# Values of two groups in parts, thirty idle products at the start, and new orders of the engines' programs

## The diff under test

`values` of group 0 is split: `early_v@0` does the first three of its four token tiles (12 of its 20 products), and `values.1@0` does the rest, with other steps between. For group 7 `early_v@7` does the first two of the three token tiles of `values.0@7`. `heat` issues products of the identity with itself, 22 before the first transpose of x and 8 before the second; they go to a PSUM bank that is not yet in use. The lists of all five engines are put in another order: among others `turn_v@0` moves ahead of `project.Q0@1`, `warm.3` moves behind `project.Q3@1`, and the gate and up weights are loaded in another order, two of the gate's earlier.

```diff
+V_EARLY = {0: 3, 7: 2}
...
-load_x.0 load_x.1 load_scales load_x.2 load_x.3 load.KV@0 load.Q@0 load.Q@1 load.KV@1 load_rope load.KV@2 load_mask
-load.Q@3 load.Q@2 load.KV@3 load.O@0 load.Q@4 load_own load.KV@5 load.KV@4 load.O@1 load.Q@5 load.O@2 load.Q@6
-load.O@3 load.KV@6 load_up.0 load.Q@7 load.KV@7 load.O@5 load.O@4 load_gate.0 load_gate.1 load_gate.2 load_up.2
-load.O@6 load_gate.3 load_up.1 load_up.3 load.O@7 load_wide load_down store"""
+load_x.0 load_x.1 load_scales load_x.2 load_x.3 load.KV@0 load.Q@0 load.Q@1 load.KV@1 load_mask load_rope load.KV@2
+load.Q@3 load.Q@2 load.KV@3 load.O@0 load_own load.Q@4 load.Q@5 load.KV@4 load.KV@5 load.O@1 load_gate.0 load.KV@6
+load.Q@6 load_gate.1 load.O@2 load_gate.3 load.O@3 load.Q@7 load.KV@7 load_gate.2 load.O@5 load.O@4 load_up.0
+load_up.3 load.O@6 load_up.1 load.O@7 load_wide load_up.2 load_down store"""
...
-turn_x.0 turn_x.1 turn_x.2 turn_x.3 begin.0 begin.1 begin.2 begin.3 project.Q0@0 project.Q1@0 project.Q2@0
-project.Q3@0 project.V0@0 project.V1@0 project.V2@0 project.V3@0 project.K0@1 project.K1@1 project.K2@1 project.K3@1
-project.Q0@1 project.Q1@1 warm.10 project.Q2@1 warm.3 project.Q3@1 turn_v@0 project.V0@1 project.V1@1 project.V2@1
-scores.0@0 scores.1@0 project.V3@1 project.K0@2 scores.2@0 project.K1@2 turn.0@0 project.K2@2 scores.3@0 project.K3@2
...
-turn.1@6 project.V3@7 turn.2@6 turn.3@6 out.0@5 values.1@6 out.1@5 turn_v@7 out.2@5 scores.0@7 scores.1@7 scores.2@7
-out.3@5 turn.0@7 turn_o.1@6 scores.3@7 turn.1@7 turn.2@7 values.0@7 turn.3@7 out.0@6 turn_o.0@7 out.1@6 values.1@7
-out.2@6 turn_o.1@7 out.3@6 out.0@7 out.1@7 out.2@7 out.3@7 y.mean y.turn fill.6 unit.0 unit.1 unit.2 unit.3 unit.4
...
+heat.22 turn_x.0 heat.8 turn_x.1 begin.0 turn_x.2 turn_x.3 begin.1 begin.2 begin.3 project.Q0@0 project.Q1@0
+project.Q2@0 project.Q3@0 project.V0@0 project.V1@0 project.V2@0 project.V3@0 project.K0@1 project.K1@1 project.K2@1
+project.K3@1 turn_v@0 project.Q0@1 project.Q1@1 warm.10 project.Q2@1 project.Q3@1 warm.3 project.V0@1 project.V1@1
+project.V2@1 scores.0@0 scores.1@0 project.V3@1 project.K0@2 project.K1@2 project.K2@2 turn.0@0 turn.1@0 project.K3@2
+scores.2@0 project.Q0@2 scores.3@0 project.Q1@2 project.Q2@2 turn.2@0 project.Q3@2 project.V0@2 early_v@0 turn_v@1
+project.V1@2 turn.3@0 scores.0@1 scores.1@1 project.V2@2 project.V3@2 scores.2@1 project.K0@3 values.1@0 project.K1@3
+project.K2@3 scores.3@1 project.K3@3 project.Q0@3 turn.0@1 turn.1@1 turn_o.1@0 project.Q1@3 project.Q2@3 scores.0@2
...
+turn_o.1@6 scores.2@7 turn.0@7 turn.1@7 scores.3@7 early_v@7 turn.2@7 out.0@6 out.1@6 values.0@7 turn.3@7 out.2@6
+turn_o.0@7 values.1@7 turn_o.1@7 out.3@6 out.0@7 out.1@7 out.2@7 out.3@7 y.mean y.turn fill.6 unit.0 unit.1 unit.2
...
-            def values(g, half):
-                i, first, end, dst = pv_part(g, half)
-                pe.wait_ge(pt_copied, turn_of(g, end - 1) + 1)
+            def early_v(g):
+                early = V_EARLY[g]
+                pe.wait_ge(pt_copied, turn_of(g, early - 1) + 1)
                 after(pe, o_lo_set, g)
-                if i == 0:
+                if g == 0:
                     wait_first(6)
-                if i == NKV:
-                    pe.wait_ge(s_masked, TT * NKV)
+                tokens_of(g, 0, early, o_bank)
+
+            def tokens_of(g, first, end, dst):
                 for u in range(first, end):
                     for t in range(u + 1):
                         last = nc.tensor.matmul(dst[:, u * HD:(u + 1) * HD], pt[:, t, u], v_sb[:, t], start=t == 0,
                                                 stop=t == u)
-                last.then_inc(pv_done, 1)
+                return last
+
+            def values(g, half):
+                i, first, end, dst = pv_part(g, half)
+                pe.wait_ge(pt_copied, turn_of(g, end - 1) + 1)
+                if first == 0 and g in V_EARLY:
+                    first = V_EARLY[g]
+                elif first == 0:
+                    after(pe, o_lo_set, g)
+                    if i == 0:
+                        wait_first(6)
+                if i == NKV:
+                    pe.wait_ge(s_masked, TT * NKV)
+                tokens_of(g, first, end, dst).then_inc(pv_done, 1)
 
...
+            def heat(times):
+                pe.wait_ge(ident_set, 1)
+                both = ident[:].bitcast(BF16)
+                for _ in range(times):
+                    nc.tensor.matmul(pt_bank[1][:, 0:2 * P], both[:, 0:P], both, start=True, stop=True)
```

More of the change, by code:

```diff
@@ L84 @@
+load.Q@3 load.Q@2 load.KV@3 load.O@0 load_own load.Q@4 load.Q@5 load.KV@4 load.KV@5 load.O@1 load_gate.0 load.KV@6
+load.Q@6 load_gate.1 load.O@2 load_gate.3 load.O@3 load.Q@7 load.KV@7 load_gate.2 load.O@5 load.O@4 load_up.0
+load_up.3 load.O@6 load_up.1 load.O@7 load_wide load_up.2 load_down store"""
 POOL_STEPS = """
-norm_x.2 convert.Q@0 convert.Q@1 convert.KV@1 sine@0 set_mask convert.KV@2 add_pairs@1 convert.Q@3 convert.Q@2 sine@1
-add_pairs@2 convert.KV@3 cosine@2 sine@2 rope_sum@2 convert.Q@4 add_pairs@3 convert.KV@4 cosine@3 sine@3 rope_sum@3
@@ L87 @@
[L87 to L90, removed]
-ACT_STEPS = """
-root.0 root.1 root.2 xt_hi.0 root.3 convert.KV@0 xt_hi.1 xt_hi.2 xt_hi.3 scaled.K0@0 scaled.Q0@0 scaled.Q2@0
-scaled.V0@0 scaled.K0@1 swap@0 scaled.Q0@1 scaled.Q2@1 scaled.V0@1 copy_v@0 table.Exp exp.0@0 exp.1@0 scaled.K0@2
@@ L94 @@
[L94 to L103, removed]
@@ L104 @@
-out_hi.1@6 copy_pt.1@7 copy_pt.2@7 exp.3@7 copy_pt.3@7 out_hi.0@7 out_hi.1@7 split_hi.4 split_hi.3 z_hi.0 z_hi.1
-y.keep z_hi.2 z_hi.3 table.Sqrt split_hi.6 y.root table.Silu silu.0 split_hi.5 silu.1 silu.2 h_hi.0 split_hi.7
-split_hi.8 h_hi.1 split_hi.9 split_hi.10 h_hi.2 split_hi.11 silu.3 h_hi.3"""
+norm_x.2 convert.Q@0 convert.Q@1 convert.KV@1 sine@0 set_mask convert.KV@2 convert.Q@3 add_pairs@1 convert.Q@2
+convert.KV@3 sine@1 add_pairs@2 cosine@2 sine@2 rope_sum@2 convert.KV@4 convert.Q@4 add_pairs@3 cosine@3 sine@3
@@ new lines @@
+rope_sum@3 split_hi.0 convert.KV@5 convert.Q@5 add_pairs@4 convert.Q@6 cosine@4 sine@4 convert.KV@6 rope_sum@4
+convert.O@2 add_pairs@5 convert.O@3 cosine@5 sine@5 rope_sum@5 convert.Q@7 convert.KV@7 add_pairs@6 cosine@6 sine@6
+rope_sum@6 convert.O@4 convert.O@5 split_lo.0 add_pairs@7 cosine@7 sine@7 rope_sum@7 set_mean convert.O@6 convert.O@7
+widen split_hi.1 split_lo.1"""
+ACT_STEPS = """
+root.0 root.1 xt_hi.0 root.2 root.3 convert.KV@0 xt_hi.1 xt_hi.2 xt_hi.3 scaled.K0@0 scaled.Q0@0 scaled.Q2@0
@@ new lines @@
+scaled.V0@0 scaled.K0@1 swap@0 scaled.Q0@1 scaled.Q2@1 copy_v@0 table.Exp scaled.V0@1 exp.0@0 scaled.K0@2 exp.1@0
+swap@1 copy_pt.0@0 scaled.Q0@2 copy_pt.1@0 exp.2@0 scaled.Q2@2 copy_pt.2@0 exp.3@0 scaled.V0@2 convert.O@0 copy_pt.3@0
+swap@2 exp.0@1 scaled.K0@3 norm_o.1@0 copy_v@1 exp.1@1 exp.2@1 scaled.Q0@3 out_hi.1@0 copy_pt.0@1 scaled.Q2@3
+copy_pt.1@1 exp.3@1 copy_pt.2@1 scaled.V0@3 copy_pt.3@1 exp.0@2 swap@3 scaled.K0@4 convert.O@1 copy_v@2 copy_pt.0@2
+exp.1@2 norm_o.1@1 scaled.Q0@4 exp.2@2 scaled.Q2@4 copy_pt.1@2 copy_pt.2@2 out_hi.1@1 scaled.V0@4 exp.3@2 copy_pt.3@2
@@ new lines @@
+scaled.K0@5 swap@4 exp.0@3 exp.1@3 exp.2@3 copy_v@3 scaled.Q0@5 copy_pt.0@3 copy_pt.1@3 norm_o.1@2 scaled.Q2@5
+copy_pt.2@3 exp.3@3 scaled.V0@5 copy_pt.3@3 out_hi.1@2 exp.0@4 scaled.K0@6 swap@5 exp.1@4 copy_v@4 norm_o.1@3
+scaled.Q0@6 copy_pt.0@4 exp.2@4 copy_pt.1@4 scaled.Q2@6 exp.3@4 copy_pt.2@4 scaled.V0@6 out_hi.1@3 copy_pt.3@4 exp.0@5
+swap@6 exp.1@5 norm_o.1@4 scaled.K0@7 copy_v@5 exp.2@5 copy_pt.0@5 out_hi.1@4 exp.3@5 copy_pt.1@5 scaled.Q0@7
+copy_pt.2@5 copy_pt.3@5 scaled.Q2@7 exp.0@6 exp.1@6 norm_o.1@5 copy_v@6 copy_pt.0@6 scaled.V0@7 copy_pt.1@6 swap@7
@@ L107 @@
+exp.2@6 exp.3@6 out_hi.1@5 copy_pt.2@6 copy_pt.3@6 split_hi.2 split_hi.4 norm_o.1@6 copy_v@7 exp.0@7 exp.1@7
+out_hi.1@6 copy_pt.0@7 copy_pt.1@7 exp.2@7 copy_pt.2@7 exp.3@7 copy_pt.3@7 table.Sqrt out_hi.0@7 out_hi.1@7 split_hi.3
+z_hi.0 z_hi.1 y.keep z_hi.2 z_hi.3 split_hi.5 y.root table.Silu split_hi.6 silu.0 split_hi.8 silu.1 split_hi.9
+split_hi.7 silu.2 h_hi.0 h_hi.1 split_hi.11 split_hi.10 silu.3 h_hi.2 h_hi.3"""
 DVE_STEPS = """
-look.0 moment.0 look.1 variance.0 moment.1 variance.1 inverse.0 scale.K norm_x.0 look.2 inverse.1 moment.2 variance.2
@@ L109 @@
-look.3 scale.Q moment.3 inverse.2 norm_x.1 variance.3 xt_lo.0 inverse.3 norm_x.3 scale.V xt_lo.1 xt_lo.2 xt_lo.3
+look.0 moment.0 variance.0 look.1 scale.Q inverse.0 moment.1 norm_x.0 variance.1 look.2 inverse.1 moment.2 scale.K
+variance.2 look.3 norm_x.1 moment.3 inverse.2 variance.3 xt_lo.0 inverse.3 scale.V norm_x.3 xt_lo.1 xt_lo.2 xt_lo.3
 paired.K1@0 paired.K2@0 paired.K3@0 paired.Q1@0 paired.Q3@0 paired.V1@0 add_pairs@0 paired.V2@0 paired.V3@0
 paired.K1@1 paired.K2@1 paired.K3@1 paired.Q1@1 cosine@0 paired.Q3@1 rope_sum@0 paired.V1@1 paired.V2@1 masked.0@0
-masked.1@0 paired.V3@1 masked.2@0 paired.K1@2 paired.K2@2 paired.K3@2 masked.3@0 paired.Q1@2 cosine@1 paired.Q3@2
@@ L113 @@
[L113 to L127, removed]
@@ L128 @@
-PE_STEPS = """
```

(52 more changed lines are left out.)

## The program it belongs to

```python
x = x + attention(layernorm(x))
x = x + ffn(layernorm(x))
# attention: 32 query heads, 8 key/value heads of 128, causal, rotary embedding;
# q, k, v and o weights are 4-bit codes (int32) with a scale per 128 rows:
w = (codes - 8) * repeat(scales, 128, axis=0)
out = softmax(q @ k.T * 128 ** -0.5 + mask) @ v
# ffn: rmsnorm, then (silu(nx @ gate.T) * (nx @ up.T)) @ down.T, inner size 1792
```

## The kernel as it stood

| what | value |
|---|---|
| median of 3 runs | 177.09 us (176.6 to 183.15) |
| profiled execution | 177.03 us, span 175.2 us |
| busy TensorE, VectorE, ScalarE, GpSimd | 156.5, 143.1, 126.3, 112.1 us |
| TensorE idle before its first transpose | 8.21 us |
| TensorE busy from 8 to 12, 12 to 24, 24 to 28, 28 to 35 us | 2.22, 11.84, 1.95, 6.56 us |
| granted TensorE clock, 24 to 28 and 28 to 35 us | 0.80, 0.87 |
| TensorE busy from 35 to 115, 115 to 125, 125 to 130 us | 78.58, 9.42, 4.17 us |
| TensorE busy from 130 to 170 us | 39.80 us |
| from one 128x128 f16 product to the next, 13.5 to 16.0 us | 0.107 us |
| the same, 22.3 to 23.1 us | 0.055 us |
| the same, 26.5 to 28.7 us | 0.107 us |
| last product of the first keys ends (chain) | about 16.7 us |

### Profiler output for the unedited kernel

How to read it: one execution, slowest core, us unless ns; L and a number is a source line. 1 busy time by engine, 2 the same in 40 slices (tenths; PEclk the granted TensorE clock), 3 DMA queues, 4 the chain that set the end, 5 groups by cost and what they waited for, 6 DMA issues and landing times.

```text
span 175.2 us, 3705 instructions; the slowest of 8 cores (172.8 to 175.2 us)
## 1 busy us (share of the span) xinstructions
PE 156.5 (89%) x1231; PEld 121.5 (69%) x1231; DVE 143.1 (82%) x380; ACT 126.3 (72%) x280; POOL 112.1 (64%) x62
## 2 busy tenths in 40 slices
PE   0169959989999999999999999999989999999992
PEld 0159446446677877688868868867769978888971
DVE  0694999879689879989969989979789699928951
ACT  3064583999998999769689986998565679458510
POOL 1024629984999999999999999999599900000000
PEclk9999996999999999999999999999999999999999
DMA  5999999544199999940799999846309920000001
GB/s 136 261 290 336 317 323 346 204 129 176 20 343 297 337 346 308 326 191 0 239 279 311 297 331 333 369 144 193 155 0 357 367 122 0 0 0 0 4 0 60
DMA packets 6210, 36.12 MB, mean 206 GB/s; under 512 B 688, under 2 KB 944, under 8 KB 2992
## 3 DMA queue, kind: packets, MB, share of 16 engines
q1 hardware_dynamic: 6192, 35.89, 61.7%
HBM read 35.62 MB, written 0.26 MB: 205 GB/s over the span
## 4 chain that ended last, share of the span: by engine, by line
PE 75%; ACT 8%; DVE 6%; DMA 4%; issue 4%; SPq 1%; DVEq 0%; ACTq 0%
PE bank L1015 11%; PE bank L965 10%; PE bank L975 8%; PE bank L1041 7%; PE bank L961 6%; PE bank L1082 6%; PE bank L1083 6%; PE bank L1084 5%; PE bank L994 4%; DMA up<-x 4%; ACT part L635 3%; PE bank L1002 2%; PE bank L1058 2%; PE bank L1023 2%; DVE yt L794 2%
## 5 line engine op out<-in xcount | busy, mean ns | idle before, releaser
L794 DVE SCALAR_TENSOR_TENSOR yt<-bank,scales_sb,yt 128x128 f32<-128x128 f32 x112 | 31.1, 344 | 2.6 <-PE bank L1041 2.5
L430 POOL TENSOR_SCALAR codes<-codes_in 128x2048 f16<-128x2048 int32 (+1 forms) x15 | 23.3, 1552 | 5.2 <-DMA codes_in<-qkv_codes 4.2
L757 DVE SCALAR_TENSOR_TENSOR acc<-bank,scales_sb,acc 128x512 f32<-128x512 f32 x32 | 24.0, 749 | 3.1 <-PE bank L965 1.3
L965 PE MATMUL bank<-xt_hi,codes 128*128 128x512 f16 x60 | 22.9, 382 | 1.0 <-ACT part L635 0.3
L965 PE MATMUL bank<-xt_lo,codes 128*128 128x512 f16 x60 | 22.7, 379 | 0.0
L975 PE MATMUL bank<-roped 128*128 128x128 f32 (+3 forms) x64 | 22.5, 446 | 0.2 <-DVE lowest L767 0.2
L455 POOL TENSOR_TENSOR swapped<-swapped,rope_sb 128x1024 f32<-128x1024 f32 x8 | 19.0, 2370 | 5.4 <-ACT swapped L647 5.4
L961 PE MATMUL bank<-xt_hi,codes 128*128 128x128 f16 x128 | 18.1, 225 | 3.0 <-ACT part L635 2.6
L1015 PE MATMUL bank<-v_sb,pt 128*128 128x128 f32 x160 | 19.8, 278 | 0.7 <-ACT pt L482 0.7
L653 ACT ACTIVATE probs<-probs,lowest 128x128 f32<-128x128 f32 (+3 forms) x32 | 18.3, 573 | 2.6 <-DVE lowest L767 2.5
L738 DVE SCALAR_TENSOR_TENSOR pair<-bank,scales_sb,part 128x128 f32<-128x128 f32 x64 | 17.9, 344 | 2.6 <-PE bank L961 2.3
(11 more groups left out here) (133 smaller groups left out, 404.5 us busy)
## 6 DMA issues: line engine op xcount, KB each, us to landing
codes_in<-qkv_codes SPq DMA_DIRECT2D x8, 1024.0 KB, 10.5
codes_in<-o_codes SPq DMA_DIRECT2D x8, 1024.0 KB, 9.9
codes_in<-qkv_codes SPq DMA_DIRECT2D x8, 512.0 KB, 8.3
codes_in<-down_w SPq DMA_DIRECT2D x1, 3584.0 KB, 15.2
up<-up_w SPq DMA_DIRECT2D x3, 1024.0 KB, 15.7
gate<-gate_w SPq DMA_DIRECT2D x3, 1024.0 KB, 16.1
up<-x SPq DMA_DIRECT2D x4, 256.0 KB, 4.7
rope_sb<-rope SPq DMA_DIRECT2D x1, 1024.0 KB, 16.3
```

The costliest lines, as they stand in the source:

```text
L430: last = ops.tensor_scalar(dst, src, -8.0, 1.0, ALU.add, ALU.mult)
L757: last = nc.vector.scalar_tensor_tensor(out=dst, in0=src[:], scalar=by, in1=so_far, op0=ALU.mult, op1=ALU.add)
L794: nc.vector.scalar_tensor_tensor(out=yt[:, nb], in0=out_bank(nn)[:, nb * OWN:(nb + 1) * OWN], scalar=o_sc[:, nb, nn:nn + 1], in1=yt[:, nb] ...
L965: last = nc.tensor.matmul(dst[:], wk[:, kb], xx[:, kb], start=xx is xt_hi, stop=xx is xt_lo)
```

## On the chip

The kernel now needs 1.9% more time.

| | before | after |
|---|---|---|
| median of 4 runs | 177.23 us | 180.75 us (179.81 to 182.44) |
| ratio to before | | 1.0192 (1.0144 to 1.0241) |
| profiled execution, its span | 177.03, 175.2 us | 180.00, 178.2 us |
| spans of the eight cores | 172.8 to 175.2 us | 172.8 to 178.2 us |

The new kernel is 1.9% slower.

The account below looks back on a forecast made before the run. The prediction took TensorE to bound the kernel, busy 156.5 of 175.2 us. Its terms, 0.5 - 0.2 + 0.9 + 0.7 + 0.5 = 2.4 us, took 177.1 to 174.7 us, range 172.6 to 177.0 us.

Parts of the forecast that it names:

- Start: Opening: idle products bring first-key products to full pace, 0.5 us gained; eight between the first transposes may give back 0.2 us.
- Stall: Near 25 us: the first values' transposes, moved ahead, run inside TensorE's 2.05 us wait for a scaled part, gaining 0.9 us.
- Waits and orders: Last group's values lose their 0.7 us copy wait; new orders save 0.5 us of TensorE's idle between 35 and 125 us.
- The strongest way to the other side: After the stall: late codes, or slow pace lasting longer; 4 us more at half pace costs 2 us, ending 178.3 us.

## Afterwards

### Why the prediction was wrong

The prediction was 174.7 us, from a sum of five terms; 180.75 us was measured.

**Main cause.** In the new orders a core on which TensorE's clock falls at 24 to 28 us (granted clock 0.5 for about 3.5 us, products 0.107 instead of 0.055 us apart, 1.2 instead of 2.4 GHz) loses 1.7 us before TensorE's first `scores` products and 1.75 us behind them, and the metric is the slowest of eight cores.

The second loss is shown by experiment. It is a meeting of two rope products of group 1: for the rotary embedding VectorE multiplies by the cosines and GpSimd, on a swapped copy, by the sines, and the new orders let the two start within 0.2 us of each other. On all six cores with that fall (three profiles of kernels without the wait below) GpSimd is first and VectorE's product takes 3.3 instead of 1.2 us, on the path; on the 18 others VectorE is first and nothing is lost. With one wait added that makes GpSimd's product follow VectorE's, the new kernel took 176.26 us beside 179.58 us without it (on a second chip, where the kernel before took 180.8 us), and on two cores with the same two falls of the clock the part from the first `scores` to the end took 142.5 instead of 144.3 us.

The first loss is read from rows only. VectorE paces the stretch before the first `scores`. From its first sum of the first keys to the end of its last rope product of group 0 it takes 14.2 to 14.4 us on cores whose clock does not fall in the stretch, and 15.9 to 16.1 us on the ten cores with that fall; in the old order it took 14.0 us, and 14.1 us on the one core with that fall. On the slowest core 1.0 of these 1.7 us are two VectorE rope products lengthened beside GpSimd's conversions.

The two late cores of the profile stood 3.1 and 3.7 us behind the best one at the first `scores` and 4.8 and 5.4 us at the end. Against the slowest core before: from the first `scores` to the end that core took 175.2 - 31.6 = 143.6 us, the new kernel's slowest 178.2 - 33.8 = 144.4 us. So of the 3.0 us between the slowest cores of the two profiles 2.3 us stood before the first `scores` (33.84 against 31.56 us; 1.8 us of it in VectorE's stretch), the meeting added 1.75 us and the better orders gave 1.1 us back. In two of the four new executions, 181.5 and 182.4 us, several cores had a mean clock of 0.93 to 0.97, lower than two such falls explain. A late stretch at 0.81, as the old order showed from 138 us on on the second chip, would lower a mean by 0.04 (an estimate from 0.19 over 37 of 177 us) and would fit, but no trace was taken, and that share of the median stays open.

**Start (forecast -0.5 us because idle products bring TensorE to full pace for the first keys, and +0.2 us for the products between the transposes): right in kind, wrong in size and read from one core.** With the wait in place, the idle products made the kernel 1.4 us faster (177.68 against 176.26 us); in the old order 0.7 us (180.76 against 180.07 us), and in the new orders without the wait nothing (179.61 against 179.58 us), all on the second chip. In the new orders, cores without a fall begin the first `scores` at 29.6 to 31.0 us with them and at 31.0 to 31.7 us without. But the prediction took full pace for granted once reached; it was lost again between 8 and 20 us on six of eight cores of the profile. The products 0.107 us apart were read from core 4, the one core that still ran slowly at 16 us; before the change core 1 ran none of its 32 first-key products slowly, and core 5 four, and it started the last one at 14.18 us.

**Stall (forecast -0.9 us for the transposes of the first values, moved into a 2.05 us stall of TensorE): this step failed.** They did not fill the stall, they wait themselves, 0.8 us on core 4 and 2.17 us on core 1, for VectorE's last value product. And TensorE does not pace that stretch, VectorE does, busy 13.5 of 14.0 us where TensorE was busy 10.6 us. The 0.9 us was also read from core 4 at half pace, where the transposes took 1.06 us; on core 0 before they took 0.61 us. Nothing was gained, and 0.65 us was lost: from VectorE's first sum to the first `scores` it is 14.06 us before and 14.71 us after on cores without a fall. Of this, 0.5 us is TensorE's: before, the first `scores` start 0.06 us after VectorE's last rope product, now 0.54 us. Moving the transposes back gave 180.26 us, but there the rope products met the wrong way on all eight cores, so that run does not say what the move itself costs.

**Waits and orders (forecast -0.7 us for a wait of the last group's values, and -0.5 us for small waits between 35 and 125 us): near in the sum, partly by luck.** From the first `scores` to the end a core without a fall at 24 to 28 us takes 142.5 to 142.7 us, against 143.6 to 143.9 us on all cores before: 1.1 to 1.2 us, as forecast. But the 0.7 us did not come where it was put. That wait is gone, and others stand in its place: TensorE's idle time from 105 to 140 us is 2.1 us (core 4) against 1.8 us before (core 0). From the first `scores` to 105 us idle time fell by 0.6 us, and the remaining 0.8 us is less busy time, which no run explains. The 2.8 us of idle time given for 35 to 125 us is also only 2.0 us by the table of the profile before; the other 0.8 us lies behind 125 us and holds the 0.7 us counted once already.

**The strongest way to the other side** was named as one more stretch of half pace, 2 us, 178.3 us. Such a stretch came, at 1.6 us between the value transposes and the first `scores` (8.97 to 9.0 against 7.35 us). What was missed is that a core's delay does not stay its own size: it changes which of two engines comes first at a place 10 us later, and adds 1.75 us.

**The mechanism of the meeting.** In the traces the product that starts first keeps its length (2.36 us on GpSimd, 1.22 us on VectorE), and the other is held for nearly all that is left of it (VectorE's 3.28 us are the 2.20 us that GpSimd's still had to go and 1.08 us). The Trainium skill, SBUF — State Buffer, Who interferes with whom, says that a VectorE instruction with two SBUF inputs contends with a GpSimd instruction that reads SBUF, and that issue order decides who blocks. By that rule either engine can be the one that waits, and the trace agrees: 0.14 us of lead for VectorE lengthens GpSimd's product to 3.31 us, 0.16 us of lead for GpSimd lengthens VectorE's to 3.28 us. Who leads is set by GpSimd's work before: on an undisturbed core it converts codes until just after VectorE has started (35.82 against 35.76 us); on a late core it has been idle for 1.68 us and starts with the copy it waits for, ahead of VectorE.

**The choice of the slowest core.** A kernel whose cores end at 172.8 to 174.5 us, save one or two, is a slow kernel. One new execution with no late core took 175.4 us, 0.7 us over the prediction; three others beside it, with one or two late cores each, took 179.5 to 179.7 us. The prediction summed one core's path and put the chance that one core of eight is late at nothing; on such a core the new orders lose 3.4 us.

### What to carry to other kernels

Where two steps on VectorE and GpSimd both read and write large SBUF tiles, look how far apart they start on every core, not on one: a lead of 0.15 us that holds on six cores turned round on the other two. A wait that fixes the order (the one on the path first) made 179.6 us into 176.3 us here, and cost the undisturbed cores nothing: from the first `scores` to the first `values` they took 9.1 us with it and without. Price an order by what it does to a core that comes 1 to 3 us late, and give the forecast a term for the slowest of eight. Before counting a move as filling a stall, check in the timeline that the moved step's own input is there and that the stalled engine sets the next step's start at all.

### What the runs showed of the hardware

The clock did not hold after the idle products. With 22 products of 256 columns from 1.5 us on, the first transposes, at 6.5 to 7.5 us, took 0.63 instead of 1.08 us on six of eight cores; then TensorE waited for x, and a granted clock of 0.5 for about 3.5 us followed between 8 and 20 us on six of eight cores. The Trainium skill, TensorE: Matmul & The Clock Gate, What's actually happening, says that the clock follows how busy the array has lately been and gives it half rate when idle. By that the pace that the idle products bring could be lost again, and in this profile it was, on some cores and not on others with the same program; what decides between them was not settled.

On the experiments' chip the old order ran at a granted clock of about 0.81 from 138 us to the end with the idle products in front, and had the same mean clock (0.95 to 0.96) without them, and the new orders did not in any profile there. The Trainium skill, TensorE: Matmul & The Clock Gate, Seeing it yourself, describes a current limit that takes a whole die to 13/16, 0.81, of the clock. The number agrees; but where page and measurement differ the measurement decides: here mean clocks of 0.957, 0.958, 1.00 and 1.00 were seen on the four cores of one die, two by two, not on the whole die. Why the orders differ in it is open.
